# A four-layer transformer block: GpSimd's order in the recurrence, the queues of the joining loads, and the shape of the last stage

**Trace summary.** One profiled execution on the slowest core, in us unless ns is written; L12 is line 12 of the kernel. 1 busy time (PEld: TensorE's weight loads), 2 busy tenths in 40 slices (PEclk: granted clock), 3 DMA queues, 4 the chain that ended last, 5 costly groups with the idle time before them and its releaser, 6 DMA issues. The chain is left out here.

```text
span 2757.0 us, 51072 instructions
## 1 busy us (share of the span) xinstructions
PE 2419.9 (88%) x17522; PEld 1131.3 (41%) x17672; DVE 1990.0 (72%) x3849; ACT 1461.3 (53%) x1885; POOL 353.6 (13%) x700
## 2 busy tenths in 40 slices
PE   4525787799999889999999999999999999995787
PEld 4423566566666513332323323323233233324666
DVE  8493233466656589998989989989899899934554
ACT  4423333433333326666666666666666666683433
POOL 3402144422221330000000000000000000002000
PEclk9757888899999969999999999999999999997999
DMA  4525745201211230101010101010101000000000
GB/s 133 122 64 126 212 137 141 56 1 39 77 39 50 77 104 17 32 17 32 17 33 17 32 17 32 17 33 16 33 17 28 21 24 25 20 1 6 23 16 23
DMA packets 126201, 132.60 MB, mean 48 GB/s; under 512 B 27632, under 2 KB 101744, under 8 KB 125808
## 3 DMA queue, kind: packets, MB, share of 16 engines
q1 hardware_dynamic: 124640, 126.81, 17.1%
q0 software_dynamic: 1024, 2.10, 0.4%
q10 hardware_dynamic: 272, 0.26, 0.0%
HBM read 74.17 MB, written 46.14 MB: 44 GB/s over the span
## 5 line engine op out<-in xcount | busy, mean ns | idle before, releaser
L1608 ACT ACTIVATE e_Pt<-e_psS 128x1024 f32<-128x1024 f32 x1024 | 992.4, 1021 | 492.4 <-PE e_psS L1642 489.4
L1512 DVE TENSOR_REDUCE e_mx<-e_psM 128x1 f32<-128x512 f32 x1024 | 659.0, 687 | 58.8 <-PE e_psM L1633 55.4
L1512 DVE TENSOR_REDUCE mx<-e_psM 128x1 f32<-128x512 f32 x984 | 633.2, 687 | 76.0 <-PE e_psM L1633 72.7
L1653 PE MATMUL e_psO<-e_Pt,e_Vh 128*32 128x512 f32 x4096 | 548.7, 608 | 0.7 <-ACT e_Pt L1608 0.7
L1633 PE MATMUL e_psM<-e_XS,e_QS 96*128 96x512 bf16 x1536 | 532.0, 386 | 5.8 <-DVE e_mx L1512 5.1
L1642 PE MATMUL e_psS<-e_QS,e_XS 128*128 128x512 bf16 x1426 | 433.6, 380 | 23.1 <-issue 14.7
L1633 PEld LDWEIGHTS e_psM<-e_XS,e_QS 96*128 96x128 bf16 x1536 | 148.2, 97 | 478.0 <-DVE e_mx L1512 227.1
L1642 PEld LDWEIGHTS e_psS<-e_QS,e_XS 128*128 128x128 bf16 x1536 | 147.7, 98 | 170.2 <-ACT e_Pt L1608 24.0
L1583 POOL TENSOR_TENSOR e_M<-e_mneg,e_one 128x16 bf16<-128x16 f32 x32 | 7.1, 221 | 1382.4 <-DVE e_mneg L1517 1382.3
L1265 ACT ACTIVATE m_sg<-m_psG 128x512 f32<-128x512 f32 x64 | 38.2, 597 | 255.0 <-PE m_psG L1325 254.9
L1653 PEld LDWEIGHTS e_psO<-e_Pt,e_Vh 128*32 128x32 f32 x4096 | 80.8, 108 | 215.1 <-issue 213.5
(11 more groups left out here) (252 smaller groups left out, 2609.6 us busy)
## 6 DMA issues: line engine op xcount, KB each, us to landing
e_QS<-qp SPq DMA_DIRECT2D x144, 64.0 KB, 2.5
e_XS<-xp SPq DMA_DIRECT2D x144, 64.0 KB, 2.5
kv<-a_vs SPq DMA_DIRECT2D x8, 1024.0 KB, 9.4
d_kn<-kv SPq DMA_DIRECT2D x32, 256.0 KB, 3.1
d_kg<-kv SPq DMA_DIRECT2D x64, 128.0 KB, 2.8
d_tbd<-tn SPq DMA_DIRECT2D x128, 64.0 KB, 2.2
vx<-m_vst SPq DMA_DIRECT2D x8, 1024.0 KB, 6.3
e_Vh<-vx SPq DMA_DIRECT2D x32, 256.0 KB, 2.7
```

The source lines that it names most:

```text
L1512: v.reduce_max(mx[r % 2][:, t, q:q + 1], psM[place(t * NQC + q) % MB][:], AX.X).then_inc(max_used, 1)
L1608: a.activation(Pt[kt % 2][:, half * 2 * QC:(half + 1) * 2 * QC], psS[half][:].rearrange("p a c -> p (a c)"), ACT.Exp, scale=float(d) ** -0 ...
L1653: last = t_.matmul(psO[32 * j:32 * j + 32], Vh[r % 2][:, kt], Pt[kt % 2][:, j * QC:(j + 1) * QC], start=(kt == 0), stop=(kt == KT - 1))
```

**Timings so far.**

| what | us |
|---|---|
| median of 3 runs | 2765.57 |
| the profiled execution, its own time | 2758.78 |
| its span in the trace | 2757.0 |
| VectorE busy / ScalarE busy / GpSimd busy | 1990.0 / 1461.3 / 353.6 |
| TensorE busy | 2419.9 |
| first joining load issued, first turned tile of it on TensorE | at 172.16, at 181.56 |
| last low block issued to its store, in the joining | at 266.46 (2.02 long) |
| first state product of the recurrence | at 288.19 |
| last output addition on VectorE | at 2752.27 |

**Reference program.**

```python
x = x + _L0_attn_ref(_layernorm(x, axis=-1), ...)   # tanh, static product, gated delta recurrence over L, norm with gamma and beta
x = x + _L0_ffn_ref(_layernorm(x, axis=-1), ...)    # 8 experts of 128, top 2 of 8
x = x + _L1_attn_ref(_layernorm(x, axis=-1), ...)   # softmax attention, 16 heads, then out_w and out_b
x = x + _L1_ffn_ref(_layernorm(x, axis=-1), ...)    # 768 hidden, silu(gate) * up, then down
return x

# the last of them
wg = _dequant(w_gate, x.dtype); wu = _dequant(w_up, x.dtype); wd = _dequant(w_down, x.dtype)
h = jax.nn.silu(x @ wg.T) * (x @ wu.T)
return h @ wd.T

# the recurrence of the first, per head
S = lam * S
u = beta * (v_t - jnp.einsum('kv,k->v', S, k_t))
S = S + k_t[:, None] * u[None, :]
o = jnp.einsum('kv,k->v', S, q_t)
```

**Change tried.**

- `phase_t`: the loads of the even groups are issued by GpSimd's queue and those of the odd groups by SyncE's, where SyncE issued nearly all; GpSimd's stores of low blocks are reordered around them. The scaling of the last two block pairs of the first half moves from ScalarE to VectorE.
- `phase_d`: in each iteration GpSimd does `steps` and `add_output` ahead of `scale_raw`; SyncE issues the store of the raw values ahead of the loads of the inverse, and their load ahead of the loads of rows.
- `phase_e`: the constants of the output product are loaded here, GpSimd adds the output bias to `X` here, and the heads' results are written to `O2` by token tile.
- `phase_f`: the loops are unrolled, the copy `ot` is gone (TensorE turns `O2` itself), the down products run two slices behind the up products in three buffers, `xh` and `yo` have two buffers each, and the norm and its neighbours stand at other places in the order.

In the hunks of `phase_f` the removed lines are left out (they stand in the kernel before).

```diff
@@ -374,25 +374,22 @@
 
         by_half = tn.rearrange("(x f t) (g n) -> f g x t n", f=2, t=C, g=2)
 
-        def load_part(eng, m, c0, c1):
+        def load_group(eng_q, eng, m):
             hf, s = m // 4, m % 2
-            for cc in range(c0, c1):
+            if m >= 2:
+                eng_q.wait_ge(a_done, 8 * (m - 1))
+            for cc in range(4):
                 x = 32 * (m % 4) + 8 * cc
                 eng.dma_start(later[s][:, cc], Tm[x:x + 8, hf].rearrange("x t h i -> x t (h i)")).then_inc(l_loaded[s], 16)
 
         @block.sync
         def _(sp):
-            def load_group(m):
-                if m >= 2:
-                    sp.wait_ge(a_done, 8 * (m - 1))
-                load_part(sp, m, 0, 2 if m == 4 else 4)
-
             sp.wait_ge(pchain, 3)
             sp.dma_start(by_half[1, 0], Tm[:, 1].rearrange("p t h i -> p t (h i)")).then_inc(z_stored, 16)
             for hf in range(2):
                 sp.wait_ge(t_ready, hf + 1)
-                for k in range(4):
-                    load_group(4 * hf + k)
+                load_group(sp, sp, 4 * hf + 1)
+                load_group(sp, sp, 4 * hf + 3)
                 for b in range(B):
                     x0 = (b * L + hf * HALF) // WT
                     for f in range(2):
@@ -415,12 +412,24 @@
                 for t in range(C):
                     last = g_.memset(Tm[:, hf, t, :, t:t + 1], 1.0)
                 last.then_inc(zeroed, 1)
-            for m in range(NM):
+            def store_low(m):
                 pool.wait_ge(b_kept, 2 * (m + 1))
                 r0 = tile_of(m, 0) * P
                 dst = tn[r0:r0 + 4 * P].rearrange("(c r t) (g n) -> r g t c n", c=4, r=4, g=2)
                 for r in range(4):
                     g_.dma_start(dst[r, 1, 0:C], low[m % 2][32 * r:32 * r + C]).then_inc(low_stored[m % 2], 16)
+
+            for hf in range(2):
+                pool.wait_ge(t_ready, hf + 1)
+                load_group(pool, g_, 4 * hf)
+                if hf == 1:
+                    store_low(2)
+                    store_low(3)
+                load_group(pool, g_, 4 * hf + 2)
+                store_low(4 * hf)
+                store_low(4 * hf + 1)
+            store_low(NM - 2)
+            store_low(NM - 1)
             for s in range(2):
                 pool.wait_ge(low_stored[s], NM // 2 * 64)
 
@@ -466,7 +475,7 @@
                 dve.wait_ge(n_stored[par], NG // 2 * 16 * GT)
             for t in range(1, C):
                 substitute(1, t)
-            for u in range(NT // 4, NT // 2):
+            for u in range(NT // 4 - 2, NT // 2):
                 blocks(u)
 
         @block.scalar
@@ -494,13 +503,11 @@
             for u in range(NT // 2):
                 if u == NT // 4:
                     keep_low(u - 1)
-                    act.wait_ge(t_ready, 2)
-                    load_part(act, 4, 2, 4)
                 act.wait_ge(turned, u + 1)
                 if u >= 2:
                     act.wait_ge(b_done, u - 1)
                 a.activation(Tf[u % 2][:].rearrange("p a f n -> p (a f n)"), psT[u % 2][:].rearrange("p a f n -> p (a f n)"), ACT.Copy).then_inc(turned_kept, 1)
-                if u < NT // 4:
+                if u < NT // 4 - 2:
                     blocks(u)
                 if u >= 1 and u != NT // 4:
                     keep_low(u - 1)
@@ -762,18 +769,18 @@
                     sp.wait_ge(s_done, 4 * NS * i)
                 if i + 1 < NI:
                     load_windows(i + 1)
+                if i >= 1:
+                    store_raw(sp, i - 1)
                 if i + 2 < NI:
                     for b in range(B):
                         sp.wait_ge(x_done[b], i + 1)
                     load_inverse(i + 2)
                 if i >= 1:
-                    store_raw(sp, i - 1)
+                    load_raw(sp, i - 1)
                 if i + 3 < NI:
                     if i >= 3:
                         sp.wait_ge(y_ready, i - 2)
                     load_rows(i + 3)
-                if i >= 1:
-                    load_raw(sp, i - 1)
 
         @block.gpsimd
         def _(pool):
@@ -792,12 +799,12 @@
             for i in range(NI):
                 if i + 2 < NI:
                     decayed(i + 2)
-                if i >= 1:
-                    scale_raw(pool, i - 1)
                 if 2 <= i < NI - 1:
                     steps(pool, pch, i - 2)
                 if 3 <= i < NI - 1:
                     add_output(pool, pch, i - 3)
+                if i >= 1:
+                    scale_raw(pool, i - 1)
 
         @block.vector
         def _(dve):
@@ -1485,6 +1492,8 @@
             load_max(0, 0)
             for i, (src, k) in enumerate(((W["fgT"], KC), (W["fuT"], KC), (W["fdT"], HC))):
                 sp.dma_start(wi[:, i].rearrange("p (k n) -> p k n", k=k), src.rearrange("(k p) n -> p k n", p=P)).then_inc(wi_loaded, 16)
+            sp.dma_start(T["ow"][:], W["owT"].rearrange("(k p) n -> p k n", p=P)).then_inc(wi_loaded, 16)
+            sp.dma_start(T["obias"][:], W["out_b"].to_broadcast([P, D])).then_inc(wi_loaded, 16)
 
             def head(n, r):
 
@@ -1528,7 +1537,7 @@
                 dve.wait_ge(o_turned, n + 1)
                 x = psM[TURN_AT % MB][:].rearrange("p (c j e) -> p j c e", c=NQC, e=32)
                 ch.link(v.reciprocal(rden[:], x[:, :, :, d]))
-                o = O2[:, bass.ds(n, 1)].rearrange("p a (j c) e -> p (a j) c e", j=NQC)
+                o = O2[:, :, bass.ds(n * d, d)].rearrange("p (j c) e -> p j c e", j=NQC)
                 v.tensor_tensor(o, x[:, :, :, 0:d], rden[:].unsqueeze(3).to_broadcast([P, NQC, NQC, d]), ALU.mult).then_inc(normed, 1)
                 dve.wait_ge(normed, n + 1)
 
@@ -1571,9 +1580,16 @@
 
             def convert_weights():
 
-                pool.wait_ge(wi_loaded, 48)
+                pool.wait_ge(wi_loaded, 80)
                 for i, w in enumerate((T["wg"], T["wu"], T["wd"])):
                     g_.tensor_copy(w[:].rearrange("p k n -> p (k n)"), wi[:, i])
+
+            def add_bias():
+
+                X = T["X"]
+                for g in range(NG):
+                    xs = X[:, g * GT:(g + 1) * GT]
+                    g_.tensor_tensor(xs, xs, T["obias"][:].unsqueeze(1).to_broadcast([P, GT, D]), ALU.add)
 
             def head(n, r):
 
@@ -1587,6 +1603,7 @@
                 ch.clear()
                 if isinstance(n, int) and n == 0:
                     convert_weights()
+                    add_bias()
 
             heads(head)(pool)
 
@@ -1702,68 +1719,49 @@
             turn_output(NH - 1, NH - 1)
 
 
+LAG = 2
+
+
 def phase_f(nc, T, W, out):
 
 
 
...
+    X, ident, O2, wg, wu, wd, ow = T["X"], T["ident"], T["O2"], T["wg"], T["wu"], T["wd"], T["ow"]
     with ExitStack() as c:
         sb = lambda n, s, dt=F32: c.enter_context(nc.sbuf_tensor("f_" + n, s, dt))
         ps = lambda n, s: c.enter_context(nc.psum_tensor("f_" + n, s, F32))
         sem = lambda n: c.enter_context(nc.semaphore("f_" + n))
...
+        otT = sb("otT", [P, KC, GTOK]); xn = sb("xn", [P, GT, D])
+        xh = [sb(f"xh{i}", [P, 2, KC, GTOK], F32R) for i in range(2)]
         st = sb("st", [P, GT, 6]); mv = sb("mv", [P, GT, 2])
         ve = sb("ve", [P, GT]); ti = sb("ti", [P, GT], I32); tj = sb("tj", [P, GT], I32); tt = sb("tt", [P, GT])
         rs = sb("rs", [P, GT]); nm = sb("nm", [P, GT])
...
+        sg = sb("sg", [P, 2, GTOK]); hf = sb("hf", [P, LAG + 1, GTOK]); hp = sb("hp", [P, LAG + 1, 2, GTOK], F32R)
+        yo = [sb(f"yo{i}", [P, GT, D]) for i in range(2)]
 
         psT = ps("psT", [P, KC, GTOK]); psY = ps("psY", [P, GT, D])
         psG = [ps(f"psG{i}", [P, GTOK]) for i in range(2)]; psU = [ps(f"psU{i}", [P, GTOK]) for i in range(2)]
         psP = psT[:].rearrange("p k (j c) -> p (k j) c", c=D)
...
+        chain = sem("chain")
+        turned_o = sem("turned_o"); kept_o = sem("kept_o"); projected = sem("projected")
         stats = sem("stats"); normed = sem("normed"); turned = sem("turned"); high = sem("high"); low = sem("low")
         g_done = sem("g_done"); silu_done = sem("silu_done"); h_done = sem("h_done"); hh_done = sem("hh_done"); hl_done = sem("hl_done")
...
+        down_done = sem("down_done"); y_done = sem("y_done"); stored = [sem(f"stored{i}") for i in range(2)]
         block = c.enter_context(nc.Block())
...
+        RH = LAG + 1
 
         @block.sync
         def _(sp):
...
+            for g in range(NG):
+                sp.wait_ge(y_done, g + 1)
+                sp.dma_start(out[g * GTOK:(g + 1) * GTOK].rearrange("(j p) c -> p j c", p=P), yo[g % 2][:]).then_inc(stored[g % 2], 16)
+            for i in range(2):
+                sp.wait_ge(stored[i], NG // 2 * 16)
 
         @block.scalar
         def _(act):
             a = nc.scalar
 
...
             def keep(g):
                 act.wait_ge(turned_o, g + 1)
                 a.activation(otT[:], psT[:], ACT.Copy).then_inc(kept_o, 1)
@@ -1771,105 +1769,104 @@
             def norm(g):
                 act.wait_ge(stats, g + 1)
```

(182 more changed lines are left out.)

30 lines of the change are left out of this document (removed).

**After the run.** The edit saved 3.0% of the run time.

The changed kernel takes 2682.71 us (median of 4 runs, 2677.35 to 2683.48), the kernel before took 2766.64 us beside it (median of 4, 2759.42 to 2767.93). The ratio is 0.9702 with a 95% interval of 0.9683 to 0.9721: 83.9 us faster by the medians. The two traced executions took 2758.78 and 2682.88 us, with spans of 2757.0 and 2680.8 us, so the traces have 76.2 us to explain.

The account below looks back on a forecast made before the run. The prediction took three stages to run one after another, each bound by a different chain, so gains add: 32 + 15 + 10 + 35 + 1 - 2 = 91 us, hence 2765.6 - 91 = 2675 us, between 2650 and 2706.

Parts of the forecast that it names:

- Recurrence: Recurrence stage: with old work done first and raw store and load issued earlier, VectorE's waits for GpSimd nearly vanish: 32 us.
- Joining: Joining: two queues start the first half about 5 us sooner, the hole closes, two scaling groups move to VectorE: 15 us.
- Start of the last stage: Start of last stage: bias load of 3.4 us and three VectorE operations slowed beside GpSimd's additions; together 10 us.
- Full groups: Last stage: a full group falls from 30.6 to 25.6 us with later down products and no output copy: 35 us.
- the last group's 1 us: Last stage, last group: a gain of 1 us, counted beside the 35 us of the full groups.
- Bias addition in the attention stage: Attention stage, where TensorE sets the pace: GpSimd's bias additions moved there lose at most 2 us.
- The strongest way to the other side: Recurrence: late scaling stalls 16 iterations 5 us, GpSimd's loads issue at 4 us each; slower last stage; 2785 us; slower 0.02.

**Why the prediction was right, and where it was wrong.**

The measured outcome, 83.9 us less (2766.64 to 2682.71), has one main cause and a second one. The main cause is the last stage: put into the kernel before by itself it took the time from 2763.94 to 2720.83 us, and in the traces of the whole change the stage fell from 267.2 to 217.7 us. The second is GpSimd's order in the recurrence: that reordering of two calls alone took the time to 2734.69 us, and the stretch was 221.1 us long in its trace, against 246.4 to 253.7 us in four traces with the old order. The forecast was 2675 us with a range of 2650 to 2706; the sum of its terms was 91 us, where the medians give 83.9 and the two traces 76.2.

- **Recurrence, forecast 32 us.** The argument was that VectorE stood 34.7 us, in seven waits, behind GpSimd's residual addition, that 22 us of this reaches the state's chain, and that the lower clock behind each stall adds the rest. Right in the mechanism and nearly in size: 28.1 us in the traces. But the terms met the sum with some luck. One of the seven waits, 7.1 us long, stands behind the last step of the state and is there after the change as before, so 27.7 us in six waits could reach the chain. The six steps with a wait were 17.9 us longer than in the changed kernel where the forecast had 22, and the steps behind them 13.8 us where it had left 10 for the clock: the granted clock was 0.65 in a stalled stretch, with steps of up to 4.8 us instead of 3.1. About 3.9 us went the other way at the start of the recurrence, where TensorE waited 7.9 us for a load of the inverses instead of 5.5. What the forecast gave to both reorderings together belongs to GpSimd's alone. With SyncE's order alone the stretch took 233.2 us, with GpSimd's alone 221.1, with both 220.6: two cures of one wait, which do not add.
- **Joining, forecast 15 us: this step failed.** It said that with two queues issuing the loads the first half would start about 5 us sooner, and allowed nothing for the transfers slowing each other. It started 3.9 us later: 13.3 us after the inverses were ready instead of 9.4. The hole before the second half did close (10.8 to 1.7 us), but the second half then took 2.8 us longer. The move of two groups of scaling to VectorE could give little: one took 2.3 us there and about 3.0 on ScalarE, at most 1.5 us for both. What was left is 3.6 us in the traces, and 4 us by the medians with the joining changed alone (2763.94 to 2759.99, ratio 0.9968 to 0.9995). The mistake was to count the time in which a queue issues and not the time in which the transfers share the DMA engines. When SyncE's first loads were held back until GpSimd's had landed, those four loads landed in 4.8 us (median) instead of 7.1, the first tile came after 8.0 us, and the stretch from the inverses to the first product with the state was 107.0 us instead of 112.4. The Trainium skill has this rule, in "DMA: Bandwidth & Descriptors", section "Issuing engines are not separate DMA queues": the DMAs of several engines run on the same 16 DMA engines and interleave, and a second issuing engine saves only issue time. The traces agree: the issue time was saved (2.6 us for four loads on GpSimd's queue, 7.1 us for four on SyncE's), and the first half still started 3.9 us later.
- **Start of the last stage, forecast 10 us.** From the last transposes of the attention to the first gate product it took 32.6 us before and 19.6 after: 13.0 us. The forecast's two parts, 3.4 us for the load of the constants and 6.3 us for three VectorE operations of 2.3 us beside GpSimd's additions, are both gone in the trace (the three now take 0.17 us each). In the kernel with the last stage alone, and in the changed kernel with the down products one slice behind instead of two, this piece took 22.4 us, which is 10.2 us less than before and the forecast's size. The other 2.8 us are mostly the clock: the first output product took 3.7 us at a granted clock of 1.00 in the changed kernel and 6.3 us at 0.58 and 0.59 in those two, with the same instructions. The Trainium skill, in "SBUF — State Buffer", section "SBUF: two separate sides", says that VectorE, in its two-port modes or with two inputs in SBUF, and GpSimd share a pair of ports as an exclusive lock, held for a whole instruction. The trace agrees as far as it goes: the three operations took 2.24 to 2.26 us and GpSimd's additions 2.3 us each. The additions' removal from the stage was not run by itself, so the port as the cause of the 2.3 us is argued and not shown.
- **Full groups, forecast 7 x 5 = 35 us.** The forecast followed the waits to 25.6 us a group; six groups took 25.6 us on the mean, against 30.3. From the first to the last gate product the stage lost 36.4 us (229.2 to 192.8), where the forecast had 36 with the last group's 1 us. Right in the size. What it is made of, at full granted clock: 29.0 us before, 28.9 with the loops written out, 26.6 with the new order and no copy, 24.9 with the down products two slices behind. So the new order, the dropped copy and the second buffers of `xh` and `yo` together gave about 2.3 us a group and the distance with its third buffer 1.7 us; the straight code gave nothing that can be told from the spread of the groups. The order, the copy and those buffers were not separated. The mean fell by 4.7 us and not by the 4.1 us of a group at full clock, as three of six groups ran with the clock at 1.00 after, and one of six before.
- **Bias addition in the attention stage, forecast at most 2 us of loss.** The stretch took 1471.9 us before and 1474.3 after, but it was 1471.4 to 1474.2 in five traces without the addition and 1471.7 to 1474.9 in three with it: no loss that can be seen. While GpSimd's additions ran, VectorE's maxima took 689 ns, as elsewhere (687).

The strongest way to the other side was that GpSimd would come too late with the scaling, and that its queue would need 4 us a load. Neither came: in the changed kernel the output on VectorE waited once, for 7.1 us and behind the last step of the state, and GpSimd issued a load in 0.6 us.

**What to carry to other kernels.**

On an engine that works in order, put the work that others wait for ahead of the work that must itself wait for a late transfer; check which of two reorderings cures the wait before counting both. A second issuing queue shortened the issue here and not the landing; it paid to let the transfers that were needed first land before the next ones started. Before a difference between two iterations is explained by their code, compare their granted clock.

**What the runs showed that I had not expected.**

- The granted TensorE clock fell in every second group of the changed last stage although TensorE was busy 92% of it (24.24 of 26.30 us) and its waits were at most 1.9 us. Four gate and four up products in a row, which took 2.0 to 2.1 us elsewhere, took 3.4 us in its slow part. This costs 1.4 us in every second group, and I don't know what would prevent it.
- Four loads of 128 KB took 7.1 us to issue on SyncE's queue and 2.6 us on GpSimd's; in the recurrence SyncE issued loads of 64 KB in 0.42 us each (median; 0.31 to 1.73). Why the first are so slow to issue was not tried.
- The reordering of calls on an engine that was busy 13% of the time gave more than a third of the whole gain.
